# Two TensorE steps moved inside a head group, and two VectorE operations written in another form

### Which function is being tuned?

```python
Q = jnp.einsum('bsd,hkd->bhsk', x, WQ)
K = jnp.einsum('bsd,hkd->bhsk', x, WK)
V = jnp.einsum('bsd,hkd->bhsk', x, WV)
scores = jnp.where(causal, jnp.einsum('bhqd,bhkd->bhqk', Q, K) / math.sqrt(d_k), -jnp.inf)
attn = jnp.einsum('bhqk,bhkv->bhqv', jax.nn.softmax(scores, axis=-1), V)
attn_out = jnp.einsum('bhsv,hdv->bsd', attn, WO)
...
aff = x @ centroids.T
assign = jnp.argmax(aff, axis=1)          # one expert a token
alpha = sigmoid(aff[assign])
h = relu(layernorm(x, ln_g[e], ln_b[e]) @ w1[e].T + b1[e])
y = alpha * (x + h @ w2[e].T + b2[e]) + (1 - alpha) * x
...
x = x + layernorm(attn_out(layernorm(x)))
x = x + layernorm(ffn(layernorm(x)))
```

### What was edited?

In group 2 of each iteration, `transpose_shift(nxt, 0)` moves from behind `scores_far` to ahead of it, and `project_qk(new)` moves from behind `weigh_values(t, 1)` to the place right behind `transpose_shift`, also ahead of `scores_far`. Two VectorE instructions, the second half of `shift_parts` and the last step of `choose`, become two-operand instructions without the multiplication by 1.0.

```diff
@@ step() of TensorE, inside "for gr in range(NG)"
                     if gr == 1 and (ln or last):
                         affinities_and_ranks(i.plus(-3), ln, last)
+                    if gr == 2 and nxt:
+                        transpose_shift(nxt, 0)
+                    if gr == 2 and new:
+                        project_qk(new)
                     if gr == 3 and old:
                         transpose_on(old)
                     if t:
                         scores_far(t, gr)
-                    if gr == 2 and nxt:
-                        transpose_shift(nxt, 0)
                     if gr == 1 and new:
                         transpose_x(new)
                     if nxt:
...
                     if gr > 0 and t:
                         weigh_values(t, gr - 1)
-                    if gr == 2 and new:
-                        project_qk(new)
                     if gr == 1 and old:
                         transpose_o(old)
@@ shift_parts() of VectorE
-                v.scalar_tensor_tensor(out=nmp[:, p, half, 1], in0=src, scalar=1.0, in1=nmp[:, p, half, 0],
-                                       op0=ALU.mult, op1=ALU.subtract).then_inc(s["nm_d"], 1)
+                v.tensor_tensor(nmp[:, p, half, 1], src, nmp[:, p, half, 0], ALU.subtract).then_inc(s["nm_d"], 1)
@@ choose() of VectorE, n == 3
-                    last = v.scalar_tensor_tensor(
-                        out=b.pick(hot, 2, 2), in0=down[:, :].unsqueeze(1).to_broadcast([P, 2, E]), scalar=1.0,
-                        in1=b.pick(key, 2, 2).unsqueeze(2).to_broadcast([P, 2, E]), op0=ALU.mult, op1=ALU.is_equal)
+                    last = v.tensor_tensor(b.pick(hot, 2, 2), down[:, :].unsqueeze(1).to_broadcast([P, 2, E]),
+                                           b.pick(key, 2, 2).unsqueeze(2).to_broadcast([P, 2, E]), ALU.is_equal)
```

### What does the profiler show before the change?

One profiled execution on the slowest core, in us unless ns is written; L12 is line 12 of the kernel. 1 busy time (PEld: TensorE's weight loads), 2 busy tenths in 40 slices (PEclk: granted clock), 3 DMA queues, 4 the chain that ended last, 5 costly groups with the idle time before them and its releaser, 6 DMA issues.

```text
span 407.7 us, 11164 instructions
## 1 busy us (share of the span) xinstructions
PE 330.6 (81%) x3642; PEld 265.4 (65%) x3642; DVE 327.9 (80%) x1215; ACT 236.9 (58%) x574; POOL 239.6 (59%) x321
## 2 busy tenths in 40 slices
PE   2447979999999999999999998988415999899940
PEld 1225667776776777776777776755314999899930
DVE  7846789969889889898898898777660999899980
ACT  2202567576576675684774864655204788788940
POOL 4831364565385585674664766558360388788883
PEclk9998999999999999999999999999555999999985
DMA  7563574664553544625535537012036667767600
GB/s 219 109 114 52 91 171 89 90 121 89 82 104 74 91 94 53 114 75 73 110 71 80 116 71 102 21 41 67 16 95 161 180 174 189 201 171 196 193 30 6
DMA packets 34680, 42.78 MB, mean 105 GB/s; under 512 B 5465, under 2 KB 25053, under 8 KB 33088
## 3 DMA queue, kind: packets, MB, share of 16 engines
q1 hardware_dynamic: 31744, 37.43, 45.0%
q0 software_dynamic: 2304, 4.37, 3.2%
q10 hardware_dynamic: 576, 0.27, 0.3%
HBM read 30.59 MB, written 11.66 MB: 104 GB/s over the span
## 4 chain that ended last, share of the span: by engine, by line
PE 42%; DVE 17%; issue 11%; DMA 11%; ACT 9%; POOL 8%; SPq 1%; POOLq 0%; DVEq 0%; ACTq 0%
PE O L871 6%; PE S L837 5%; PE ST L850 3%; DMA aug<-nmT 3%; DVE nmf L1113 3%; PE S L832 3%; PE MB L797 3%; ACT p L609 3%; POOL out_x L540 3%; PE O L875 2%; DMA w1s<-in_w1x 2%; DMA aug<-qk_parts 2%; PE MB L885 2%; POOL xs_rows L473 2%; ACT xn L659 2%
## 5 line engine op out<-in xcount | busy, mean ns | idle before, releaser
L1113 DVE TENSOR_REDUCE nmf<-S 128x2 f32<-128x512 f32 (+1 forms) x192 | 129.6, 682 | 33.9 <-PE S L837 25.5
L609 ACT ACTIVATE p<-ST 128x1024 f32<-128x1024 f32 x64 | 65.5, 1023 | 30.6 <-PE ST L850 30.5
L453 POOL TENSOR_SCALAR_AFFINE_SELECT p<-p 128x512 f32<-128x512 f32 x64 | 40.7, 636 | 52.6 <-ACT p L613 52.0
L449 POOL TENSOR_SCALAR_AFFINE_SELECT p<-p 128x512 f32<-128x512 f32 x64 | 40.5, 633 | 31.1 <-ACT p L609 30.8
L837 PE MATMUL S<-aug 126*128 126x128 bf16 x512 | 50.7, 221 | 0.0
L540 POOL DMA_INDIRECT out_x<-vaug,x_all x39 | 42.4, 1087 | 7.9 <-issue 7.9
L837 PEld LDWEIGHTS S<-aug 126*128 126x128 bf16 x512 | 40.3, 99 | 3.7
L832 PE MATMUL S<-causal,identb 128*128 128x256 bf16 x128 | 35.9, 281 | 7.6 <-DVE nmf L1113 7.2
L850 PE MATMUL ST<-aug 128*128 128x256 bf16 x256 | 38.5, 272 | 3.9 <-DMA aug<-nmT 2.6
L871 PE MATMUL O<-p,vaug 128*32 128x256 f32 x512 | 41.1, 390 | 0.5 <-POOL p L449 0.5
L613 ACT ACTIVATE p<-ST 128x512 f32<-128x512 f32 x64 | 38.8, 606 | 0.0
(11 more groups left out here) (162 smaller groups left out, 862.2 us busy)
## 6 DMA issues: line engine op xcount, KB each, us to landing
w1s<-in_w1x SPq DMA_DIRECT2D x39, 259.0 KB, 3.2
qk_parts<-qkp SPq DMA_DIRECT2D x16, 384.0 KB, 3.3
aug<-qk_parts SPq DMA_DIRECT2D x32, 192.0 KB
aug<-qk_parts SPq DMA_DIRECT2D x32, 128.0 KB
x_all<-xs_rows SPq DMA_DIRECT2D x39, 67.0 KB, 2.2
aug<-qk_parts SPq DMA_DIRECT2D x32, 64.0 KB
w_tab<-in_w2t SPq DMA_DIRECT2D x8, 256.0 KB
out_x<-vaug,x_all POOLq DMA_INDIRECT x39, 3.0
```

Source lines behind the costliest of these rows:

```text
L449: g.affine_select(out=v, in_=v, compare_op=ALU.is_ge, fill=0.0, base=0, pattern=[[0, 4], [1, P]], channel_multiplier=-1).then_inc(s["sel0" ...
L453: g.affine_select(out=v, in_=v, compare_op=ALU.is_ge, fill=0.0, base=0, pattern=[[0, 4], [1, P]], channel_multiplier=-1).then_inc(s["sel1" ...
L609: a.activation(p0[:, gr % 2], ST0[:, :, :], ACT.Exp, scale=SCALE).then_inc(s["exp0"], 1)
L1113: v.tensor_reduce(dst, S[:, n % 2].rearrange("p (j n) -> p j n", j=k), op=ALU.max, axis=AX_X, negate=True).then_inc(s["red"], 1)
```

### How long did it take before?

| | before |
|---|---|
| median of 3 runs | 408.88 us (406.36 to 409.43) |
| the profiled execution: its time | 409.43 us |
| the profiled execution: its span | 407.7 us |
| TensorE (PE) busy | 330.6 us, 81% |
| VectorE (DVE) busy | 327.9 us, 80% |
| ScalarE (ACT) busy | 236.9 us, 58% |
| GpSimd (POOL) busy | 239.6 us, 59% |
| mean granted TensorE clock | 0.941 |

### Faster or slower?

The edit cost 1.2% of the run time.

| | before | after |
|---|---|---|
| median | 408.79 us, 4 runs (406.36 to 409.43) | 413.57 us, 4 runs (413.02 to 414.22) |
| ratio | | 1.0117, 95% interval 1.0082 to 1.0153 |
| span of the profiled execution | 407.7 us | 412.4 us |
| TensorE, VectorE, ScalarE, GpSimd busy | 330.6, 327.9, 236.9, 239.6 us | 330.5, 325.9, 237.5, 240.5 us |

A forecast was written before the change was run, and what follows sets the result against it. The prediction took TensorE and VectorE, nearly full and feeding each other in group 2, as the bound. From 408.9 us it added 9 us for twelve delayed iterations and took off 2 us given back: 416 us, range 410.5 to 420.

The forecast's parts named there:

- VectorE's path to the residue: Group 2: VectorE works without a gap from the third reduction to the residue releasing ScalarE, so the loss stays in the period.
- The delay of the third reduction: Group 2: the reduction waits for scores behind the projection; VectorE loses about 0.75 us an iteration, 9 us over twelve iterations.
- The give-back: VectorE's L1238, seemingly held by GpSimd's mask, gets free as the mask comes earlier: 0.2 us an iteration, 2 us in all.
- The net: Whole kernel: 9 us lost to the late reduction less 2 us given back, added to 408.9 us, for 416 us.
- The new forms of two VectorE instructions: Two VectorE instructions on 16 elements, where L1130 already takes 0.17 us: nothing expected of them on the path.
- The transpose's lost filler: Group 2: scores_far no longer runs during VectorE's split of the maxima; the transpose, released by VectorE, starts no earlier.
- The other side: Second half: projection ready 0.7 us earlier moves copy, residue and last exponential ahead, taking back all 9 us and more: 406 us.

### Why was the prediction right in its direction, and what it mis-sized?

The forecast was 416 us, between 410.5 and 420, and slower by over 1% with a chance of 0.73. Measured were 413.57 us, a ratio of 1.0117. Its interval of 1.0082 to 1.0153 shows that the kernel became slower, and has room on both sides of that 1%.

The main cause of the slowdown: `project_qk`, put ahead of the next scores, has to wait until `divide` has read its PSUM bank (0.42 us, and 0.41 for the transpose before it), and the scores behind it come late. VectorE's third reduction of the group (`maxima`, which needs those scores) starts 2.35 us after the transpose instead of 1.84, and the period of the attention pipeline grows from 15.82 to 16.09 us. With the projection moved alone the kernel took 413.41 us, a ratio of 1.0089 (1.0057 to 1.0122), at the same period of 16.09 us.

The same move has a second effect that nearly ties with the late scores. GpSimd's mask of `scores_far` follows the projection through ScalarE, so it too comes 0.74 us earlier, and a running mask holds VectorE's small instructions. In the changed kernel with one short VectorE instruction put earlier the mask held nothing, and with the late scores alone the period was 16.06 us, 0.24 of the 0.27 us more. With the projection early but behind those scores, the reduction was on time at 1.84 us, and with the mask's new place alone the period was 15.98 us, 0.16 more than before. So keeping the scores on time would have saved only 0.11 of the 0.27 us.

- **VectorE's path to the residue sets the period.** Shown. The prediction had the delay pass from the third reduction through the residue (the difference that VectorE takes from the projection and its bfloat16 copy) to ScalarE and the next iteration. ScalarE's copy of it started 0.71 to 0.72 us after it in all eight traces, at the end of a wait of 2.57 us in the changed kernel. In eight traces the period was the start of the residue, counted from the transpose, plus 11.34 to 11.38 us, while that start moved between 4.18 and 4.75 us.
- **The delay of the third reduction: predicted 0.75 us, measured 0.51.** Right mechanism, wrong size. The prediction let the projection last its full 1.13 us and added 0.3 and 0.5 us behind it. Matmuls overlap: the next step started 0.97 us after the projection, and the reduction 0.75 us after that, so that it took 1.72 us from the projection's start where the prediction had 1.85 (its own three terms make 1.93). And the projection started 0.63 us after the transpose, where the prediction had 0.74: it followed the end of `divide` by 0.06 us and not by the 0.15 that was taken over from the transpose.
- **The give-back: predicted 0.2 us an iteration, measured about 0.25.** The size was close, the picture too narrow. The prediction named one small instruction that GpSimd's mask holds up. With that instruction moved away the kernel stayed at a ratio of 1.001 (0.9984 to 1.0036), and the next one took 0.45 us instead of 0.15. What counts is when the mask ends while VectorE waits for it. With the mask cut to one column in the kernel before, which leaves the causal mask of four heads undone, the period fell to 15.53 us and the time to 404.89 us, a ratio of 0.990 (0.985 to 0.9949): the old order paid 0.29 us a period there, and the change stopped paying it.
- **The net: predicted 0.75 - 0.2 = 0.55 us, measured 0.27 an iteration.** Of the miss of 0.28 us, 0.24 is the delay of the reduction, the term that was mis-sized, and about 0.05 the give-back. The forecast of 416 us was 2.4 us above the 413.57 measured. That it came so near is in part luck: twelve iterations of 0.27 us make 3.2 us and a time of 412 us, and the other 1.6 us of the measured 4.8 are not in the mechanism. Part of them may be scatter: the kernel before had medians of 408.79, 409.66 and 407.91 us in three sets of launches, and all 15 launches of the changed kernel have a median of 413.15 us (411.06 to 415.62). With the transpose alone moved, the same sum gives 2.2 us where 2.2 were measured. Twelve late intervals between the transposes of the two profiled executions sum to 3.1 us; the rest of the 4.7 us between their spans is not one effect of the change. The start up to the first transpose, ahead of every moved step, was 0.8 us longer, the next three intervals 2.4 us longer, and the part behind the last transpose 1.7 us shorter. Of the 2.4 us, 2.1 lie in one interval (18.35 us against 16.29); with one instruction of the changed kernel moved it was 15.89, so it is not a fixed cost of the new order. How much of the other remainders belongs to the change stays open.
- **The new forms of two VectorE instructions: nothing expected, nothing seen.** The reason given, 16 elements and 0.17 us, does not fit what they take. The last step of `choose` took 742 ns in the median before and 739 after (shortest 163 and 156), and ended in both together with a GpSimd instruction that ran beside it. The second half of `shift_parts` took 175 ns in the median in both forms, but in ten of the 16 iterations one of its two took 0.61 to 0.62 us, beside a mask, in both forms. So the new form lifted neither hold; that the forecast of nothing came true is in part luck. With the old forms and the projection moved alone the period is that of the whole change. The forms were not run alone.
- **The transpose's lost filler.** The prediction saw that nothing would run ahead of the transpose any more, and gave this no cost of its own. With the transpose alone moved it cost a ratio of 1.0063 (1.0034 to 1.0092): not through the third reduction, which stayed in place, but because the projection behind it, ScalarE's copy, the exponential and the mask all came 0.2 us later, and VectorE waited for the mask's end. In the whole change that way is off the path, since the mask is early.
- **The other side, in which the earlier projection lets everything behind it go ahead.** The prediction priced this at 406 us. It did not come about even where the scores stay ahead of the projection: at 409.65 us (ratio 1.0046, 1.0013 to 1.0079) the mask, 0.74 us earlier, held another pair of VectorE instructions for 0.44 us, more than the 0.30 that were saved.

### What carries over to other kernels?

Before a step is moved up in an engine's order, ask what ends its own wait at the new place, and what stands behind it: here a wait of 0.42 us for a shared PSUM bank was moved in front of the scores that the busiest path needs. Then follow everything the step releases: with the projection 0.22 us later or 0.74 us earlier, the same GpSimd mask held another VectorE instruction than before, and each position had its own price (0.48 and 0.44 us against 0.30). A wait of this kind shows as a longer duration of a tiny instruction, not as idle time; look for small operations whose longest is several times their shortest, and take away what holds them rather than move the one that is held.

### What did the runs show of the hardware?

A GpSimd mask of 128x512 elements in SBUF (0.63 to 0.67 us) held VectorE instructions of 2 to 16 elements until it ended: `scalar_tensor_tensor` with two SBUF inputs (0.61 and 0.79 us for a pair that else takes 0.35), `tensor_tensor` with two (0.44 instead of 0.14), and, which I had not expected, a `tensor_scalar` with one tensor input (0.63 and 0.45 instead of 0.15). A `reciprocal` of two elements that started 0.07 us into a mask took its 0.16 us and was not held. Reductions from PSUM beside it kept their 0.65 to 0.69 us. The Trainium skill, "SBUF — State Buffer", section "SBUF: two separate sides", says that a VectorE instruction with two SBUF inputs and a GpSimd instruction that reads SBUF share a port pair as an exclusive lock, held for the whole instruction by whichever starts first. By the Trainium skill, "SBUF — State Buffer", section "Who interferes with whom", `tensor_scalar` can take it as well, in a two-port mode. The trace agrees in all of these rows.

A mask is not the only GpSimd instruction beside which this shows. The last step of `choose` ends with GpSimd's part of the residue in the kernel before (146.15 and 146.12 us), and in the changed kernel as well:

```profile
145.41 0.74 DVE L1220 SCALAR_TENSOR_TENSOR hot<-down,key 128x16 bf16<-128x16 f32 x1
```

```profile
144.97 1.15 POOL L443 TENSOR_TENSOR qkp<-res,qkp 128x512 bf16<-128x512 f32 x1 [0.37 <-ACT qkp L583]
```

A longer duration alone is no lost time, though. With the projection early but behind the scores, a `tensor_scalar` started at 143.52 us took 0.37 us instead of 0.15, but the next VectorE instruction started 0.07 us behind it, as in the other traces.

An instruction that started 0.02 us ahead of the mask, or 0.01 us behind its recorded start, was not held (0.15 us both times). In the trace with one short instruction moved behind the residue, another one 0.01 us behind a mask's recorded start was held for its whole length:

```profile
148.58 0.65 DVE L1130 SCALAR_TENSOR_TENSOR nmp<-nmf,nmp 128x16 bf16<-128x16 f32 x1
```

```profile
148.57 0.64 POOL L453 TENSOR_SCALAR_AFFINE_SELECT p<-p 128x512 f32<-128x512 f32 x1 [0.28 <-ACT p L613]
```

So recorded starts a hundredth apart do not tell which of the two goes first, and an order can change price by half a microsecond over a shift of a few hundredths.

In the profiled execution after the change, TensorE idled 2.47 us for a DMA early on, and the granted clock then stood at 0.50, the 1.2 GHz level, for the next 3 us: four matmuls that take 0.60 us elsewhere took 1.04. This is the stretch from 55 to 58 us (start and end, its length, then busy us and instructions of TensorE, its weight loads, VectorE, ScalarE and GpSimd, granted clock, DMA share, GB/s):

```profile
55.00:58.00 3.00, 3.00 (x23) 2.23 (x27) 1.10 (x4) 1.62 (x2) 2.61 (x3) 0.50 0.85 244
```

The kernel before waited 2.03 us in the same place and kept its clock at 1.00. The six variants waited 0.69 to 2.08 us there and kept it too, also the one that is the changed kernel but for one moved instruction (0.97 us). It is one of the differences outside the steady iterations that the two profiled executions have, and it was not tested whether the change brings it about.
